# Attention loop: rows normalized by ScalarE, masking first in VectorE's turn, division first in GpSimd's

### What does this kernel compute?

```python
x = x + _L1_gnn_ref(_layernorm(x), adj, Wq, bq, Wk, bk, Wv, bv, Wo, bo)   # third layer
x = x + _L1_ffn_ref(_layernorm(x), expert_sel, keys, values)             # fourth layer

def _layernorm(x, axis=-1, eps=1e-05):
    return (x - mean(x)) / sqrt(var(x) + eps)

def _L1_gnn_ref(h, ...):
    q, k, v = (split_heads(h @ W.T + b) for W, b in (...))
    scores = where(adj == 0, -inf, q @ k.T / sqrt(32))
    out = softmax(scores) @ v
    return out @ Wo.T + bo

def _L1_ffn_ref(xt, expert_sel, keys, values):
    sel = sigmoid(xt @ expert_sel.T)          # 32 experts
    sel_val, sel_idx = top_k(sel, 2)          # the best two of each row
    h = relu(einsum('td,edh->teh', xt, keys))
    return einsum('teh,te,ehv->tv', h, w, values)
```

### What does the change do?

VectorE no longer writes the normalized rows. It makes mean and variance, and negates the mean; GpSimd multiplies it with the inverse deviation into a shift; ScalarE writes both normalized blocks as scale times row plus shift, at the start of its next turn. VectorE's turn begins with the masking, with the settling behind it, and it takes the reciprocals before the residual and adds the value bias last. GpSimd divides before it makes the deviations. TensorE projects queries and keys right behind the routing scores, then the output, then the values, which go to another bank of PSUM; the score matmuls no longer wait for the values. The scatter has one semaphore for each side.

```diff
@@ TensorE
-                        pe.wait_ge(v_sb.sem, v_sb.at(s, 1))
...
-                            last = mm(ps[:, 1, D:2 * D], bothT[:, 1, k], wqkv[:, 2, k], start=k == 0, stop=k == 1)
+                            last = mm(ps[:, HEADS, 0:D], bothT[:, 1, k], wqkv[:, 2, k], start=k == 0, stop=k == 1)
...
                         if has(s, 1):
                             score(s + 1)
+
+                            pe.wait_ge(v_sb.sem, v_sb.at(s + 1, 1))
...
                         if has(s, 2):
-                            project_values(s + 2)
+                            project(s + 2)
                         if has(s, 0):
                             project_out(s)
                         if has(s, 2):
-                            project(s + 2)
+                            project_values(s + 2)
@@ ScalarE
+                    def normalize(s, parity):
+                        act.wait_ge(rstd_ready.sem, rstd_ready.at(s + 3, 2))
+                        if has(s, 0) and has(s, -2):
+
+                            act.wait_ge(scattered[parity], scattered_of(s - 2, parity))
+                        both = []
+                        if has(s, 3):
+                            both.append((1, x[:, 1 - parity], xn[:]))
+                        if has(s, 0):
+                            both.append((0, acc[:, bass.ds(s, 1)].rearrange("p a d -> p (a d)"), x3n[:, parity]))
+                        hold(act)
+                        for n, src, dst in both:
+                            last = a.activation(dst, src, ACT.Identity, bias=shift[:, n:n + 1], scale=rstd[:, n:n + 1])
+                        last.then_inc(normed.sem, 1)
+
                     def turn(s, parity):
+                        if has(s, -1) or has(s, 2):
+                            normalize(s - 1, 1 - parity)
@@ GpSimd
                     def deviations(s, part):
+                        if not isinstance(s, int) or s > -3:
+
+                            pool.wait_ge(normed.sem, normed.at(s + 2, 1))
                         pool.wait_ge(var_ready.sem, var_ready.at(s + 3, 1))
                         g.tensor_tensor(rstd[:, part], var[:, part], c["minus_half"][:, part], ALU.pow).then_inc(rstd_ready.sem, 1)
+                        pool.wait_ge(rstd_ready.sem, rstd_ready.at(s + 3, 1))
+                        pool.wait_ge(mean_ready.sem, mean_ready.at(s + 3, 1))
+                        g.tensor_tensor(shift[:, part], mv[:, part, 0], rstd[:, part], ALU.mult).then_inc(rstd_ready.sem, 1)
...
+                        if has(s, 1):
+                            divide(s + 1, 1 - parity)
                         if has(s, 0) or has(s, 3):
                             deviations(s, slice(0 if has(s, 0) else 1, 2 if has(s, 3) else 1))
-                        if has(s, 1):
-                            divide(s + 1, 1 - parity)
@@ VectorE
+                    def moments(s, parity):
...
                         dve.wait_ge(stats_step.sem, stats_step.at(s + 3, 1))
+                        if not isinstance(s, int) or s > -3:
+
+                            dve.wait_ge(rstd_ready.sem, rstd_ready.at(s + 2, 2))
                         carry(nc, c)
...
                         v.tensor_scalar(var[:, part], mv[:, part, 1], LN_EPS, None, ALU.add).then_inc(var_ready.sem, 1)
+                        v.tensor_scalar(mv[:, part, 0], mv[:, part, 0], -1.0, None, ALU.mult).then_inc(mean_ready.sem, 1)
+
+                    def turn(s, parity):
+                        if has(s, 1):
+                            mask_scores(s + 1, 1 - parity)
+                        if has(s, -2):
+                            settle(s - 2, parity)
+                        if has(s, -1):
+                            route(s - 1)
                         if has(s, 1):
                             reciprocals(s + 1)
-                        dve.wait_ge(rstd_ready.sem, rstd_ready.at(s + 3, 1))
-                        if has(s, 0) and has(s, -2):
-
-                            dve.wait_ge(scattered.sem, scattered.at(s - 2, 2))
-                        hold(dve)
-                        for n, src, dst in both:
-                            last = v.tensor_scalar(dst, src, mv[:, n, 0:1], rstd[:, n:n + 1], ALU.subtract, ALU.mult)
-                        last.then_inc(normed.sem, 1)
-
-                    def turn(s, parity):
-                        if has(s, -2):
-                            settle(s - 2, parity)
-                        if has(s, 1):
-                            mask_scores(s + 1, 1 - parity)
-                        if has(s, 2):
-                            add_bias(s + 2, parity)
-                        if has(s, -1):
-                            route(s - 1)
                         if has(s, 0):
                             add_residual(s)
                         if has(s, 0) or has(s, 3):
-                            layernorms(s, parity)
+                            moments(s, parity)
+                        if has(s, 2):
+                            add_bias(s + 2, parity)
```

More of the change, by code:

```diff
@@ L1860, in phase_experts @@
             rstd = sb("d_rstd", [P, 2])
+            shift = sb("d_shift", [P, 2])
             xn = sb("d_xn", [P, D])
@@ L1890, in phase_experts @@
             var_ready = count("var_ready", 1)
-            rstd_ready = count("rstd_ready", 1)
+            mean_ready = count("mean_ready", 1)
+            rstd_ready = count("rstd_ready", 2)
             normed = count("normed", 1)
@@ L1915, in phase_experts @@
             settled = count("settled", 1)
-            scattered = count("scattered", 2, 16)
+            scattered = [attention.enter_context(nc.semaphore("d_scattered%d" % n)) for n in range(2)]
             stats_step = count("stats_step", 1)
@@ L1924, in has, with scattered_of @@
                 return not isinstance(s, int) or 0 <= s + ahead < NB
+            def scattered_of(s, side):
+                return s * 16 + (32 - 16 * side)
             def loads_of(s, ahead, side):
@@ L2142, in scatter @@
                             g.indirect_dma_start(xs_rows, bass.IndirectOffsetOnAxis(ap=row_now[:, side, n:n + 1], axis=0),
-                                                 x3n[:, side], None).then_inc(scattered.sem, 16)
+                                                 x3n[:, side], None).then_inc(scattered[side], 16)
                     def residual(s, side):
@@ L2174, in _ @@
                     run(pool, turn)
-                    pool.wait_ge(scattered.sem, scattered.at(NB, 0))
+                    for side in range(2):
+                        pool.wait_ge(scattered[side], 16 * NB)
                 @block.vector
@@ L2204, in add_bias @@
                         dve.wait_ge(v_ps.sem, v_ps.at(s, 1))
-                        v.tensor_tensor(vals[:, side], ps[:, 1, D:2 * D], bv[:], ALU.add).then_inc(v_sb.sem, 1)
+                        v.tensor_tensor(vals[:, side], ps[:, HEADS, 0:D], bv[:], ALU.add).then_inc(v_sb.sem, 1)
                     def route(s):
@@ L2236, in reciprocals @@
                         v.reciprocal(prec[:], psum[:]).then_inc(prec_ready.sem, 1)
-                    def layernorms(s, parity):
+                    def moments(s, parity):
                         both = []
                         if has(s, 3):
-                            both.append((1, x[:, 1 - parity], xn[:]))
+                            both.append((1, x[:, 1 - parity]))
                         if has(s, 0):
-                            both.append((0, row(s), x3n[:, parity]))
+                            both.append((0, row(s)))
                         if has(s, 3):
@@ L2248, in layernorms @@
                         hold(dve)
-                        for n, src, dst in both:
+                        for n, src in both:
                             last = v.bn_stats(stats[:, n], src)
@@ L2257, in layernorms @@
                         dve.wait_ge(mean_step.sem, mean_step.at(s + 3, 1))
-                        part = slice(min(n for n, _, _ in both), max(n for n, _, _ in both) + 1)
+                        part = slice(min(n for n, _ in both), max(n for n, _ in both) + 1)
                         v.tensor_scalar(var[:, part], mv[:, part, 1], LN_EPS, None, ALU.add).then_inc(var_ready.sem, 1)
+                        v.tensor_scalar(mv[:, part, 0], mv[:, part, 0], -1.0, None, ALU.mult).then_inc(mean_ready.sem, 1)
[6 more added lines that the diff above has]
+                            route(s - 1)
                         if has(s, 1):
                             reciprocals(s + 1)
-                        dve.wait_ge(rstd_ready.sem, rstd_ready.at(s + 3, 1))
-                        if has(s, 0) and has(s, -2):
-                            dve.wait_ge(scattered.sem, scattered.at(s - 2, 2))
-                        hold(dve)
-                        for n, src, dst in both:
-                            last = v.tensor_scalar(dst, src, mv[:, n, 0:1], rstd[:, n:n + 1], ALU.subtract, ALU.mult)
-                        last.then_inc(normed.sem, 1)
```

(9 more changed lines are left out.)

### Where does the old version spend its time?

One profiled execution on the slowest core, in us unless ns is written; L12 is line 12 of the kernel. 1 busy time (PEld: TensorE's weight loads), 2 busy tenths in 40 slices (PEclk: granted clock), 3 DMA queues, 4 the chain that ended last, 5 costly groups with the idle time before them and its releaser, 6 DMA issues. The chain is left out here.

```text
span 4913.8 us, 186274 instructions
## 1 busy us (share of the span) xinstructions
PE 3657.1 (74%) x74096; PEld 2658.1 (54%) x74097; DVE 2848.8 (58%) x8705; ACT 1640.1 (33%) x4452; POOL 1764.8 (36%) x2082
## 2 busy tenths in 40 slices
PE   6888888888888844777787777787865666766940
PEld 4655565556555632555555555555544555555840
DVE  5556655665566537565656555564335777775633
ACT  3433443344334421222222222222214555553210
POOL 2322332233223327443434344343113444442036
PEclk8888998899889975999889898989888999997975
DMA  2333333333333342545454545445442111112654
GB/s 76 113 123 112 100 113 123 112 100 113 123 112 100 112 144 75 146 139 149 136 158 128 157 130 158 128 141 149 137 108 58 45 43 43 43 44 70 189 161 146
DMA packets 686608, 559.84 MB, mean 114 GB/s; under 512 B 231680, under 2 KB 587136, under 8 KB 686464
## 3 DMA queue, kind: packets, MB, share of 16 engines
q1 hardware_dynamic: 674176, 524.76, 35.7%
q0 software_dynamic: 12288, 33.57, 2.1%
HBM read 295.47 MB, written 262.67 MB: 114 GB/s over the span
## 5 line engine op out<-in xcount | busy, mean ns | idle before, releaser
L534 PE MATMUL a_ps<-a_wqkvg,a_x1nT 128*128 128x512 f32 x1024 | 544.2, 693 | 0.0
L1476 ACT ACTIVATE c_uu<-c_ps 128x128 f32<-128x128 f32 x512 | 141.4, 276 | 936.4 <-PE c_ps L1259 936.4
L694 POOL TENSOR_TENSOR a_rnorm<-a_ss,minus_half 128x16 f32<-128x16 f32 x64 | 185.6, 2900 | 647.1 <-DVE a_ss L859 647.1
L1557 POOL TENSOR_TENSOR c_decay<-c_far,c_to_end 128x384 f32<-128x384 f32 (+2 forms) x192 | 150.2, 808 | 618.9 <-DVE c_q_mix L1660 543.3
L534 PEld LDWEIGHTS a_ps<-a_wqkvg,a_x1nT 128*128 128x128 f32 x1024 | 225.1, 226 | 269.3 <-issue 269.3
L1242 PE MATMUL c_ps<-c_uu,c_k_mix 32*32 32x64 f32 x12288 | 267.0, 239 | 62.8 <-ACT c_uu L1476 46.4
L635 ACT ACTIVATE a_tanh<-a_ps 128x512 f32<-128x512 f32 x256 | 152.2, 595 | 315.4 <-PE a_ps L534 315.4
L687 POOL TENSOR_TENSOR a_rstd<-a_var,minus_half 128x2 f32<-128x2 f32 x64 | 44.7, 698 | 589.8 <-DVE a_var L744 589.8
L1242 PEld LDWEIGHTS c_ps<-c_uu,c_k_mix 32*32 32x32 f32 x12288 | 175.8, 113 | 137.5 <-issue 137.4
L577 PE MATMUL a_ps<-a_pT,a_qk 128*128 128x256 f32 x1024 | 237.5, 385 | 0.0
L2098 ACT ACTIVATE d_probs<-d_probs,d_neg_max 128x128 f32<-128x128 f32 x512 | 198.5, 392 | 107.0 <-DVE d_neg_max L2201 107.0
(11 more groups left out here) (356 smaller groups left out, 9475.4 us busy)
## 6 DMA issues: line engine op xcount, KB each, us to landing
scratch_kqT<-a_kqT SPq DMA_DIRECT2D x128, 512.0 KB
c_kqT<-scratch_kqT SPq DMA_DIRECT2D x128, 512.0 KB, 4.1
scratch_vs<-a_vs SPq DMA_DIRECT2D x64, 512.0 KB
c_vs<-scratch_vs SPq DMA_DIRECT2D x128, 256.0 KB, 4.1
c_far<-scratch_reach SPq DMA_DIRECT2D x256, 96.0 KB, 2.7
e_tile_x<-scratch_sorted_x SPq DMA_DIRECT2D x160, 128.0 KB, 2.1
scratch_sorted_y<-e_tile_y SPq DMA_DIRECT2D x40, 512.0 KB, 3.0
scratch_gate<-a_gate SPq DMA_DIRECT2D x64, 256.0 KB
```

Source lines behind the costliest of these rows:

```text
L534: last = mm(ps[:, u, bank], x1nT[:, u, k], wqkvg[:, n, k], start=k == 0, stop=k == 1)
L694: chain.done(g.tensor_tensor(rnorm[:, u], ss[:, u], c["minus_half"][:, 0:2 * H], ALU.pow))
L1557: last = g.tensor_tensor(decay[:, :, :, at:at + n], far[:].rearrange("p t (g s) -> p t g s", g=HG)[:, :, :, at:at + n], near[:, :, :, k:k ...
```

### How long did it take before?

| what | value |
|---|---|
| time, median of three | 4909.96 us |
| profiled execution, its time | 4915.96 us |
| profiled execution, its span | 4913.8 us |
| granted TensorE clock, mean | 0.865 |
| TensorE busy | 3657.1 us, 74% |
| VectorE busy | 2848.8 us, 58% |
| ScalarE busy | 1640.1 us, 33% |
| GpSimd busy | 1764.8 us, 36% |

### What was expected?

The attention loop's 12.0 us turn was taken as bound by a circle through VectorE, then by another of 9.5 us plus 0.5, so 10.0; 2.0 us times 64 turns gives 128 us, 4910 to 4782 us, range 4740 to 4830.

### Faster or slower?

The kernel now needs 0.74% less time.

The changed kernel takes 4879.5 us (median of five runs, 4872.41 to 4882.89), the kernel before 4909.96 us (4905.52 to 4930.95 beside it). The ratio is 0.9926, with a 95% interval of 0.9900 to 0.9952: 30 us or 0.7% faster, where 128 us were forecast.

The account below looks back on a forecast made before the run.

Parts of the forecast that it names:

- masking first starts the exponentials sooner: Attention loop, VectorE's turn: masking ahead of settling starts the maximum and so the exponentials sooner; no size of its own.
- the late settling costs 0.5 us a turn by way of the scatter: Attention loop: settling behind masking releases GpSimd's scatter late; with scatter and residual before the division, 0.5 us a turn.
- 3.4 had been put for the exponentials before them: Attention loop: the eight exponentials with what lies between them take 3.4 us, ahead of the reciprocals.
- the new order keeps the score matmuls from becoming the limit: Attention loop, TensorE: queries and keys ahead of output and values keep score matmuls from limiting; no size given.
- The circle through exponentials, reciprocals, division, deviation, normalization and copies: Attention loop: dependencies from the exponentials through GpSimd's division to ScalarE's copies limit the gain, at 9.5 us a turn.
- the two normalizations (0.96 and 1.13 us) and its wait of 0.9 us for the deviation: Attention loop: normalizations and the wait for GpSimd's deviations leave VectorE, about 3.0 us a turn altogether.
- ScalarE's two normalizations: Attention loop: their time on ScalarE, about 0.9 us a turn, estimated from its 597 ns copy of 512 columns.

### Why was the prediction wrong?

**The main cause.** The forecast was 128 us faster; the change brought 30. What ate the gain is one of its own parts, masking ahead of settling in VectorE's turn. With settling put first again and all else as changed, the kernel took 4793.2 us: the rest of the change leaves 0.9771 of the time before, a gain of 112 us, and masking first takes 86 us of medians back (76 us by the two ratios). Done alone in the kernel before, masking first made it 128 us slower (5040.0 us).

**The step that failed: masking first starts the exponentials sooner, and the late settling costs 0.5 us a turn by way of the scatter.** The settling releases more than the scatter. TensorE's weighing of the values waits for it, since the weighed values go to the PSUM bank in which the settling reads the ranks. With the settling late, the weighing, the selection, the sigmoid's exponential and the routing are late in a row. VectorE waited 1.8 us a turn for that exponential. ScalarE was held up too, since its copy of the weighed values stands amid the eight exponentials, which took 4.1 us in place of 3.4. The reciprocals behind the routing came 4.8 us after the first exponential; 3.4 had been put for the exponentials before them, and with settling first they came after 3.6. With the rank matmuls in another bank, so that the weighing waited for nothing of the kind, they came after 4.3 us and the kernel took 4811.1 us. The forecast's own way, by the scatter to the division, cost nothing in the usual turn: GpSimd waited for the reciprocals before it divided (0.78 us in the turn shown), not the reverse.

**The exponentials did not start much sooner.** In the changed kernel the maximum stood ready 0.7 us before the first exponential, because ScalarE was still at the copies that stand behind the two normalizations, its new work. With settling first ScalarE waited only 0.35 us for the maximum. From the reciprocals to the next first exponential it is 6.0 us in the usual turn with masking first and 6.5 us with settling first: masking first gave 0.5 us there and took 1.2 us behind the first exponential, which makes the 10.83 us against 10.07.

**The same step missed what the late scatter falls on.** GpSimd's addition of 0.74 us, behind the scatter, came upon VectorE's routing, where a cast of 0.17 us then took 0.73; over 500 us this cast and the copy before it took 0.51 us a turn more than before. With GpSimd's addition at the end of its turn both took 0.17 us again, the reciprocals came 4.3 us after the first exponential, and the kernel took 4822.3 us. With both mended and masking still first they came after 3.6 us and the kernel took 4801.8 us, as with settling first. The two mends take 0.52 and 0.54 us off the usual turn alone and 1.23 together (10.83 to 9.60 us), but 68 and 57 us off the kernel alone and 78 together. The Trainium skill, "SBUF — State Buffer", section "SBUF: two separate sides", states that GpSimd shares one pair of ports with VectorE's operations that run in a 2-port mode or read two SBUF inputs (these only against a GpSimd operation that reads SBUF), under an exclusive lock held for a whole instruction, so that the other blocks. The trace agrees in that the cast ends within 0.04 us of the addition (4017.60 and 4017.57 us), and the addition to the variance within 0.02 us of the division (4020.41 and 4020.39 us). No run here shows in which mode these two VectorE operations ran.

**A step that was left out: the clock.** The forecast said only that the new order keeps the score matmuls from becoming the limit; its sum has no term for TensorE or its clock. In 25 of 41 turns of the changed kernel (3810 to 4277 us) TensorE ran for a part of its row at the lower level, 1.2 GHz; once this fell on queries and keys, at a mean of 0.53 from 4003.0 to 4006.6 us (3.65 us where 2.03 is the full speed). Such turns took 11.7 to 11.9 instead of 10.8 us. At a mean of 11.44 us that is 0.6 us a turn, 38 us in 63 turns; three turns at the loop's start, 12.9 to 13.3 us long at a granted clock of 0.76, are part of it. The short turns alone, 10.83 against 10.07 us with settling first, make 48 us; fewer long turns make most of what else it returned. In the kernel before, low stretches cost little: at a granted clock of 0.92 over 3800 to 4300 us all but two of its turns took 11.96 to 12.04 us (the two 12.8 and 12.9). One such stretch fell on the eight transposes of the probabilities (2.17 us from 4019.32 us on), and the turn was 0.06 us longer than its neighbour.

**What was right, in part by luck.** The circle through exponentials, reciprocals, division, deviation, normalization and copies had been put at 9.5 us, and with the rest at 10.0 us a turn. With settling first the usual turn is 10.07 us, and the circle is the one described. The nearness of the sum is luck in part. In the turn from 4000.35 us the reciprocals come after 3.6 us, the handing over takes 0.3, the division 2.0, deviation and shift with handing over 1.3 (1.0 had been put), the normalizations 1.0 until the copies start (0.9), the copies 1.5 (1.8), and the wait for the maximum 0.3. The 0.5 us put on GpSimd's scatter, its addition and the late settling are not among them: GpSimd stood idle for 2.6 us before it divided. VectorE lost the two normalizations (0.96 and 1.13 us) and its wait of 0.9 us for the deviation, as forecast. Queries and keys ahead of the output is a gain: with the output first again the kernel took 4914.0 us. That loss came with a granted clock of 0.80 in place of 0.91; the few turns of that kernel at full clock took 10.83 us, as in the changed one.

**A small term, a little off.** ScalarE's two normalizations were put at 0.9 us; they take 600 and 584 ns on average and overlap by 0.09 us, so that one pair spans 1.09 us (4010.83 to 4011.92 us). The estimate came from a copy of 512 columns out of PSUM in 597 ns, without scale and bias from memory. The Trainium skill, "ScalarE: Activation LUTs", section "What ACT_TABLE_LOAD costs", gives 186 ns plus 0.833 ns a column and about 93 ns for each operand that is a pointer. By it one takes an estimated 585 ns; the trace agrees with 584 to 600.

**What stays open.** Why the low clock comes in 25 of 41 turns of the changed kernel and in 8 of 48 with settling first (those above 10.4 us) isn't settled: TensorE is busy 73% and 75% of the loop in the two. With both parts mended the usual turn is 9.60 us, but two of five turns are long at a granted clock of 0.91, and the time is the same. Settling first with GpSimd's addition at the end of its turn wasn't run, so the better order for a kernel without these two collisions isn't known. How much the clock would leave of a shorter row can't be said from these runs.

### What carries over to other kernels?

Before an operation is moved back in an engine's turn, list everything that waits for it, also waits that protect a memory region and not data: here a wait for a shared PSUM bank made the routing, and even the exponentials, depend on bookkeeping. See also whether the engine that gets its data sooner is free to take them: here the maximum came 0.7 us before ScalarE was. Then see what the engines that it releases will run upon: a short GpSimd addition that meets tiny VectorE operations costs its own length. And when a forecast sums several moves, give each a sign of its own, because a bundle that gains 30 us can hold moves worth 112 together and one that costs 80.

### What did the runs show of the hardware?

- A cast of 128 by 2 elements on VectorE took 0.73 us in place of 0.17 while GpSimd added 128 by 256 elements, all of it in SBUF; it began 0.04 us after the addition and ended with it. An addition to 128 by 2 elements took 0.43 us in place of 0.17 beside GpSimd's division of 128 by 512 elements and ended with that.
- Small delays returned as long turns. Mending 0.5 us of the usual turn (10.83 to 10.31 and to 10.29 us) took 68 and 57 us off the kernel and 0.95 and 0.87 us off the mean turn (11.44 to 10.49 and 10.57 us), because long turns at the low clock became rare too. The granted clock over 3800 to 4300 us was 0.91 before these two mends and 0.95 and 0.98 after them.
- The opposite occurs as well: the shortest usual turn (9.60 us) came with a granted clock of 0.91 and was worth nothing against 10.07 us at 0.97.
